# A selective scan whose outer products and sums are shared out anew between the engines

**Trace summary.** One profiled execution on the slowest core, in us unless ns is written; L12 is line 12 of the kernel. 1 busy time (PEld: TensorE's weight loads), 2 busy tenths in 40 slices (PEclk: granted clock), 3 DMA queues, 4 the chain that ended last, 5 costly groups with the idle time before them and its releaser, 6 DMA issues. The chain is left out here.

```text
span 5352.8 us, 40461 instructions
## 1 busy us (share of the span) xinstructions
PE 4902.7 (92%) x14496; PEld 2349.2 (44%) x14496; DVE 3251.4 (61%) x3534; ACT 1881.3 (35%) x2677; POOL 2309.7 (43%) x1219
## 2 busy tenths in 40 slices
PE   8998989999868899968789999999999999999998
PEld 4443234467536444423333444444444344457443
DVE  1663468756457322239999999999999722103522
ACT  1554620045322111125555555555555410002100
POOL 1003420000022000019999999999999742100421
PEclk8899999999989999989999999999999999999999
DMA  2001030000010121142116436444644320000001
GB/s 75 1 1 67 32 118 24 28 17 1 9 34 1 40 68 67 50 123 53 42 40 174 133 124 179 140 133 134 181 140 124 127 82 0 24 0 27 22 16 47
DMA packets 180006, 360.84 MB, mean 67 GB/s; under 512 B 21790, under 2 KB 56734, under 8 KB 175710
## 3 DMA queue, kind: packets, MB, share of 16 engines
q1 hardware_dynamic: 171742, 330.45, 20.4%
q0 software_dynamic: 8064, 27.80, 1.4%
HBM read 300.50 MB, written 57.67 MB: 67 GB/s over the span
## 5 line engine op out<-in xcount | busy, mean ns | idle before, releaser
L2851 POOL TENSOR_TENSOR l2scan_h<-l2scan_dtx,l2scan_Bb 128x1024 f32<-128x1024 f32 x512 | 1198.2, 2358 | 30.8 <-DMA l2scan_Bb<-l_bc 15.0
L2753 PE MATMUL l2scan_yp<-l2scan_h,ident 128*128 128x512 f32 x2048 | 971.5, 608 | 115.1 <-POOL l2scan_h L2876 101.1
L2820 ACT ACTIVATE l2scan_ring<-l2scan_dt,l2scan_A 128x512 f32<-128x512 f32 x1024 | 663.9, 681 | 639.4 <-DVE l2scan_h L2932 481.0
L2753 PEld LDWEIGHTS l2scan_yp<-l2scan_h,ident 128*128 128x128 f32 x2048 | 389.3, 193 | 639.4 <-issue 481.1
L2743 PE MATMUL l2scan_low_z<-state,l2scan_Wz 128*128 128x512 f32 x1024 | 476.6, 598 | 0.3
L2876 POOL TENSOR_TENSOR l2scan_h<-l2scan_h,l2scan_Cb 128x1024 f32<-128x1024 f32 x192 | 452.1, 2355 | 8.6 <-DVE l2scan_h L2921 0.9
L2411 PE MATMUL l2in_acc<-state,l2in_W 128*128 128x512 f32 x1024 | 444.9, 595 | 10.5 <-DMA l2in_W<-l_attn_in_x 10.5
L2932 DVE TENSOR_TENSOR l2scan_h<-l2scan_ring,l2scan_Cb 128x1024 f32<-128x1024 f32 (+1 forms) x384 | 394.3, 1041 | 6.1 <-DMA l2scan_Cb<-l_bc 0.7
L2921 DVE TENSOR_TENSOR_SCAN l2scan_ring<-l2scan_ring,l2scan_carry,l2scan_h 128x512 f32<-128x512 f32 x320 | 392.7, 1273 | 0.0
L2921 DVE TENSOR_TENSOR_SCAN l2scan_ring<-l2scan_ring,l2scan_h 128x512 f32<-128x512 f32 x320 | 373.3, 1212 | 5.5 <-POOL l2scan_h L2851 5.5
L2538 PE MATMUL l2scan_oacc<-l2scan_oy,l2scan_oW 128*128 128x512 f32 x768 | 353.1, 592 | 0.0
(11 more groups left out here) (409 smaller groups left out, 7538.2 us busy)
## 6 DMA issues: line engine op xcount, KB each, us to landing
l2scan_oy<-l_y SPq DMA_DIRECT2D x192, 512.0 KB, 4.9
l2scan_Wz<-l_attn_in_z SPq DMA_DIRECT2D x64, 512.0 KB, 3.6
l2scan_oW<-l_attn_out_w SPq DMA_DIRECT2D x192, 128.0 KB, 3.3
l_xc<-l2in_xc SPq DMA_DIRECT2D x16, 1024.0 KB, 4.8
l2scan_xc<-l_xc SPq DMA_DIRECT2D x64, 256.0 KB, 5.7
l2scan_Bb<-l_bc SPq DMA_DIRECT2D x128, 128.0 KB, 6.9
l2scan_Cb<-l_bc SPq DMA_DIRECT2D x128, 128.0 KB, 7.8
l_y<-l2scan_zs SPq DMA_DIRECT2D x64, 256.0 KB, 5.5
```

Of the source, the lines that this page charges most:

```text
L2753: last = t.matmul(yp[:, :], K.ident[:, :], h[:, st % SLOTS, j, :], start=g == 0 and j == 0, stop=g == NSG - 1 and j == SGR - 1)
L2820: a.activation(bank(st, j), dt[:, q % 2, :], ACT.Exp, scale=A[:, ct, n:n + 1]).then_inc(dA_ok, 1)
L2851: g_.tensor_tensor(h[:, st % SLOTS], dtx[:, None, :].to_broadcast([P, SGR, NT]), Bb[:, g * SGR:(g + 1) * SGR, :], ALU.mult).then_inc(dBx_o ...
```

**Old kernel.**

- time, median of 3 runs: 5355.45 us (5345.69 to 5359.83)
- the profiled execution, own time: 5354.56 us
- its span: 5352.8 us
- busy share of the span: TensorE (PE) 92%, VectorE (DVE) 61%, GpSimd (POOL) 43%, ScalarE (ACT) 35%
- mean of one GpSimd multiplication by C, 128x1024: 2355 ns
- mean granted TensorE clock: 0.961

**Computes.**

```python
dt = jax.nn.softplus(jnp.einsum('blr,dr->bdl', dt_r, dt_proj_w) + dt_bias[None, :, None])
A = -jnp.exp(A_log)
def step(h, inp):
    x_t, dt_t, B_t, C_t = inp
    dA = jnp.exp(dt_t[..., None] * A)
    dBx = dt_t[..., None] * B_t[:, None, :] * x_t[..., None]
    h = dA * h + dBx
    y = jnp.einsum('bdn,bn->bd', h, C_t)      # 16 states n for each channel d
    return (h, y)
...
y = (ys + D_param[None, :, None] * xc) * jax.nn.silu(z)
return jnp.einsum('bdl,hd->blh', y, out_proj_w)
```

**Patch.** Two of the eight pairs, marked T in MAKERS, get their dBx from TensorE: dtx is transposed once for each item, the values of B stand on the diagonals of 128x128 matrices, and the product of both is written into the ring's bank; dA then goes to SBUF. The sums over the states are made by transposing passes that add up in PSUM; ScalarE copies the sum, and TensorE turns it back. ScalarE writes D*x, which is added by four more passes of the same kind, where VectorE added it before. The last step is of kind W instead of Y. The gate z and the output projection share one PSUM bank and take turns over two items. The order of the loads is changed too (left out here, with the helpers that transpose and spread B once for each chunk).

```diff
 SGR = 2
 NSG = NS // SGR
-KINDS = "YWYWYWYY"
+KINDS = "YWYWYWYW"
+MAKERS = "PPPTPPPT"
...
 
-    HELD = 2
+    SHARE = (1, 1, 2, 1, 2, 1)
...
-        return (q - CT) * PIECES // 2 - (self.HELD if q % CT == 1 else 0)
+    def pieces(self, tile, i):
+        at = tile * PIECES + sum(self.SHARE[:i])
+        return range(at, at + self.SHARE[i])
...
-        Bb = s.sb("Bb", [P, NS, NT])
+        Bb = s.sb("Bb", [P, SGR * MAKERS.count("P"), NT])
...
+        ysb = s.sb("ysb", [P, BLOCKS, P])
+        BT = s.sb("BT", [P, BLOCKS, NS])
+        dtxT = s.sb("dtxT", [P, BLOCKS, P])
+        dg = s.sb("dg", [P, SGR * MAKERS.count("T"), BLOCKS, P])
         ring = s.ps("ring", [P, BANKS, NT])
-        yp = s.ps("yp", [P, NT])
-        low_z = s.ps("low_z", [P, NT])
-        oacc = s.ps("oacc", [P, NT])
+        yT = s.ps("yT", [P, BLOCKS, P])
+        small = s.ps("small", [P, NT])
+        big = s.ps("big", [P, NT])
...
-                    if q >= 2:
-                        t.wait_ge(z_ok, q - 1)
-                    elif q:
-                        t.wait_ge(dt_ok, q)
-                    t.matmul(low_z[:, :], Wdt[:, q % 2, :], ssm[:, c % 2, :], start=True, stop=True).then_inc(dt_ready, 1)
+                    if q:
+                        t.wait_ge(dx_ok, q)
+                    t.matmul(small[:, :], Wdt[:, q % 2, :], ssm[:, c % 2, :], start=True, stop=True).then_inc(dt_ready, 1)
 
                 def z_part(q, k0, k1):
                     if k0 == 0:
                         t.wait_ge(wz_in[q % 2], 16 * (q // 2 + 1))
-                        t.wait_ge(dt_ok, min(q + 2, ITEMS))
-                        if q == ITEMS - 1:
+                        if q:
                             t.wait_ge(z_ok, q)
+                        if q % 2 and q >= CT:
+                            t.wait_ge(proj.added, (q - CT) // 2 + 1)
                     x = cols(K.X, q // CT)
                     for k in range(k0, k1):
-                        last = t.matmul(low_z[:, :], Wz[:, q % 2, k, :], x[:, k, :], start=k == 0, stop=k == KT - 1)
+                        last = t.matmul(big[:, :], Wz[:, q % 2, k, :], x[:, k, :], start=k == 0, stop=k == KT - 1)
                     if k1 == KT:
...
+
+                def out_part(q, i):
+                    tile = (q - CT) // 2
+                    if i == 0:
+                        t.wait_ge(z_ok, q + 1)
+                    for n in proj.pieces(tile, i):
+                        proj.matmuls(t, n)
 
                 def total(st):
                     q, g = divmod(st, NSG)
                     wait_hC(t, st)
                     if g == 0 and q:
+                        t.wait_ge(copied, q)
+                    for j in range(SGR):
+                        for k in range(BLOCKS):
+                            last = t.matmul(yT[:, k, :], h[:, st % SLOTS, j, k * P:(k + 1) * P], K.ident[:, :], is_transpose=True,
+                                            start=g == 0 and j == 0 and k == 0, stop=g == NSG - 1 and j == SGR - 1 and k == BLOCKS - 1)
+                    last.then_inc(summed, 1)
+
+                def turn_rows(c):
+                    t.wait_ge(ssm_in[c % 2], 16 * (c // 2 + 1))
...
+                def turn_dtx(q):
+                    t.wait_ge(dtx_ok, q + 1)
+                    if q % CT == 0:
+                        t.wait_ge(bt_ok, q // CT + 1)
+                    t.wait_ge(dt_ok, q + 1)
+                    if q >= 2:
+                        t.wait_ge(y_ok, q - 1)
+                    for k in range(BLOCKS):
+                        last = t.transpose(small[:, k * P:(k + 1) * P], dtx[:, k * P:(k + 1) * P], K.ident[:, :])
+                    last.then_inc(dx_ready, 1)
+
+                def spread(st):
+                    q, g = divmod(st, NSG)
+                    t.wait_ge(dg_ok, q // CT + 1)
+                    t.wait_ge(dx_ok, q + 1)
+                    for j in range(SGR):
+                        i = SGR * MAKERS[:g].count("T") + j
+                        wait_bank(t, st, j)
+                        for k in range(BLOCKS):
+                            last = t.matmul(bank(st, j)[:, k * P:(k + 1) * P], dtxT[:, k, :], dg[:, i, k, :], start=True, stop=True)
+                    last.then_inc(dBxT_ok, 1)
+
+                def add_skip(q):
+                    t.wait_ge(skip_ok, q + 1)
+                    for k in range(BLOCKS):
+                        last = t.matmul(yT[:, k, :], u[:, k * P:(k + 1) * P], K.ident[:, :], is_transpose=True, start=False, stop=False)
+                    last.then_inc(skipped, 1)
+
+                def turn_back(q):
+                    t.wait_ge(copied, q + 1)
+                    t.wait_ge(dt_ok, min(q + 3, ITEMS))
+                    t.wait_ge(dx_ok, min(q + 2, ITEMS))
+                    if q:
                         t.wait_ge(y_ok, q)
-                    for j in range(SGR):
-                        last = t.matmul(yp[:, :], K.ident[:, :], h[:, st % SLOTS, j, :], start=g == 0 and j == 0, stop=g == NSG - 1 and j == SGR - 1)
-                    last.then_inc(summed, 1)
+                    for k in range(BLOCKS):
+                        last = t.transpose(small[:, k * P:(k + 1) * P], ysb[:, k, :], K.ident[:, :])
+                    last.then_inc(turned_back, 1)
...
                 dt_tile(0)
+                turn_rows(0)
+                turn_dtx(0)
                 for st in range(STEPS):
                     q, g = divmod(st, NSG)
+                    s16 = g + NSG * (q % 2)
+                    if g == 5 and q:
+                        turn_back(q - 1)
                     if g != 1 and st >= 2:
                         total(st - 2)
                     if g == 0 and st:
                         total(st - 1)
-                    if q >= CT and proj.before(q) + g < proj.before(q + 1):
-                        proj.matmuls(t, proj.before(q) + g)
+                    if st + 1 < STEPS and maker(st + 1) == "T":
+                        spread(st + 1)
                     if g == 1 and q + 1 < ITEMS:
                         dt_tile(q + 1)
-                    if g == 5:
+                    if g == 6 and q + 1 < ITEMS and (q + 1) % CT == 0:
+                        turn_rows((q + 1) // CT)
+                    if g == 7:
+                        add_skip(q)
+                    if g == 7 and q + 1 < ITEMS:
+                        turn_dtx(q + 1)
+                    if s16 in (1, 13):
                         z_part(q, 0, 3)
-                    if g == 6:
+                    if s16 in (2, 14):
                         z_part(q, 3, 6)
-                    if g == 7:
+                    if s16 in (3, 15):
                         z_part(q, 6, KT)
+                    if 5 <= s16 < 11 and q >= CT:
+                        out_part(q - q % 2, s16 - 5)
                 total(STEPS - 2)
                 total(STEPS - 1)
+                turn_back(ITEMS - 1)
...
+                def keep(q):
+                    a.wait_ge(summed, (q + 1) * NSG)
+                    if q:
+                        a.wait_ge(turned_back, q)
+                    a.activation(ysb[:, :, :], yT[:, :, :], ACT.Copy).then_inc(copied, 1)
...
+                def skip(q):
...
+                    a.wait_ge(l_ok, min(q + 2, ITEMS))
+                    a.wait_ge(dtx_ok, q + 1)
+                    a.activation(u[:, :], xc[:, q % 3, :], ACT.Copy, scale=Dp[:, ct:ct + 1]).then_inc(skip_ok, 1)
...
                 def gate(q):
                     a.wait_ge(z_ready, q + 1)
                     if q >= 2:
                         a.wait_ge(y_out[q % 2], 16 * (q // 2))
-                    a.activation(zs[:, q % 2, :], low_z[:, :], ACT.Silu).then_inc(z_ok, 1)
+                    a.activation(zs[:, q % 2, :], big[:, :], ACT.Silu).then_inc(z_ok, 1)
                     a.preload_act_table_set(LOG_EXP)
...
+                def keep_dtx(q):
+                    a.wait_ge(dx_ready, q + 1)
+                    if q:
+                        a.wait_ge(dBxT_ok, made("T", q * NSG - 1))
+                    a.activation(dtxT[:, :, :], small[:, :].rearrange("p (k d) -> p k d", d=P), ACT.Copy).then_inc(dx_ok, 1)
...
+                def diagonals(c):
...
+                    for g in range(NSG):
+                        if maker(g) == "P":
+                            continue
+                        for j in range(SGR):
+                            i, n = SGR * MAKERS[:g].count("T") + j, g * SGR + j
+                            for k in range(BLOCKS):
+                                last = a.activation(dg[:, i, k, :], K.ident[:, :], ACT.Copy, scale=BT[:, k, n:n + 1])
+                    last.then_inc(dg_ok, 1)
...
                 for st in range(STEPS):
                     q, g = divmod(st, NSG)
                     c, ct = divmod(q, CT)
                     if g == 0:
                         a.wait_ge(dt_ok, q + 1)
+                    if maker(st) == "T" and st >= SLOTS:
+                        a.wait_ge(summed, st - SLOTS + 1)
                     for j in range(SGR):
```

(110 more changed lines are left out.)

32 lines of the change are left out of this document (20 added, 12 removed).

**Effect.** New time over old: 1.0329, so slower.

The changed kernel takes 5534.43 us (median of 4 runs, 5517.32 to 5537.05), beside 5356.3 us of the kernel before in the same comparison: a ratio of 1.0329, 95% interval 1.0304 to 1.0355. It is 178 us slower. The profiled execution spans 5533.4 us, at a mean granted clock of 0.945.

The account below looks back on a forecast made before the run. VectorE's T steps wait for TensorE's program: 61 us a pair for 57.7, plus 82 us over 48 items; first chunk gains about 8, diagonals, start and end cost about 6. Sum: plus 80, 5435 us, range 5330 to 5500.

Parts of the forecast that it names:

- The savings: Scan: GpSimd, VectorE and TensorE each lose work; with overlap kept, an item would take 26.5 us instead of 28.8.
- small passes: TensorE in the scan: 34 of 66 passes stay and about 108 small ones of 0.11 to 0.13 us come.
- The first stall: Even items, step 3: VectorE waits 3.4 us, as TensorE's sums wait for ScalarE's copy behind exponentials and the gate.
- The second stall: Odd items, step 3: projection, sums, products, dt and gate take 25 us, VectorE needs 19.5; stall 5.4 us.
- The old pair at 57.7 us: Scan before the change: base time of two items, against which the forecast set 61 us for the changed pair.
- 6 with the diagonals: Outside the steady items: diagonals, start and end were to cost about 6 us together.
- The first chunk: Scan's first chunk, without projection: was to gain about 8 us.
- The strongest way to the other side: Scan: queues hide both stalls, GpSimd's 26.5 us set the item, 147 us gained, 5208 us; faster had chance 0.23.

**Why the prediction was right in its direction and wrong in its size.**

The forecast was 5435 us, 80 us slower than the kernel before; measured were 5534 us, 178 us slower. An item is 128 channels by 512 tokens, taken in eight steps from 0 to 7; an even and an odd item make a pair. Steps 3 and 7 are the T steps, for which TensorE makes the product dBx; a T wait is VectorE's wait for such a product.

**The main cause.** VectorE waits for the products that TensorE now makes for two of the eight pairs of states, 6.3 us an item, because in TensorE's fixed order they stand behind other work. It was shown twice. With these two pairs back on GpSimd, and the last step's multiplication by C back on VectorE, the kernel took 5394.5 us, 140 of the 178 us less. With all of the change's work kept and only TensorE's order altered, the products ahead of the sums, the gate's products a step later and three pieces of the projection behind the odd product, it took 5371.9 us, 163 us less. So it was not the amount of work, and not the speed of VectorE, GpSimd or ScalarE: no kind of instruction that both kernels have there became more than 10 ns slower in the mean. TensorE's passes did run slower behind its waits (635 ns in the mean for 595 in the gate's products); what this alone costs was not measured.

The Trainium skill states the rule behind it (PSUM — Partial Sum Buffer, Engine vs sequencer instructions): queues of ScalarE, VectorE and GpSimd are strictly first in, first out, and TensorE's products start and complete in program order. The trace agrees: in one odd item the product starts at 3245.53, right behind the projection and the sum that stand ahead of it in the program, while VectorE has been idle since about 3241.

**The savings were right, and the waits outweighed them.** The forecast had a pair of items at 52 to 53 us of VectorE's work; the trace of the changed kernel has, in the pair from 3199 to 3263 us, 52.5 beside 11.9 us of waits. It had small passes at 0.11 to 0.13 us; they start 0.11 us apart. (Its 26 to 27 us of TensorE's work an item go with 0.11; with 0.13 its own sum gives 28.7.) The three busy engines all lost work, and all three went idle.

**The first stall was right.** In even items TensorE can't begin the new sum before ScalarE has copied the old one, behind a gate with two table loads. Forecast 3.4 us, measured 3.33 in that pair and 3.4 in the mean away from the edges of the chunks. With a gate that needs no tables, its Silu left out, it fell to 1.84 us, and the kernel took 5461.7 us; what is left there is TensorE's own order, six of the gate's products and a sum ahead of the T product. The Trainium skill puts a switch of tables at 2.66 us with its drain (ScalarE: Activation LUTs, What ACT_TABLE_LOAD costs), which would make this gate, two switches and 0.6 us of work, about 5.9 us, an estimate from that page's figure. Here the gate took 3.2 us (from 3206.21 to 3209.42), two loads of 1.28 us and 0.6 us of work; the measurement decides.

**The second stall was a little too small.** Forecast 5.4 us for step 3 of the odd item, measured 5.9 in the mean and 6.45 in that pair, with 0.92 us for a late load of the projection in it, which no term held. Moving two pieces of the projection behind the product took 114 us off (5420.9 us), this wait down to 2.5 us and that of the odd step 7 to 0.1.

**The waits of step 7 were missing.** This is the step that failed: the forecast counted 8.8 us a pair for step 3 and, without a reason, nothing for step 7. There were 0.9 us in the even and 1.7 us in the odd item in the mean (0.84 and 1.31 in that pair). The even one was gone with the gate that loads no tables. In the odd item the pass that turns the finished sum back stands ahead: it waits for the next dt, TensorE idles 3.94 us, the next passes run at half clock, and the next product is late. The wait all but went when the pieces of the projection filled that idle time. It did not go when that pass was moved behind the product: the kernel then took 5565.5 us, 31 us more, as TensorE waited for the gate and for VectorE instead. So the place of that pass alone is not the cause.

**What the forecast lacked, in sum.** The old pair at 57.7 us was a fair base: from item 15 to 62, edges of the chunks included, an old pair takes 57.9 us in the mean. The new one takes 64.4 and not 61, so the loss is 153 us there, 3.3 us an item and not 1.7. The T waits of these items are 12.6 us a pair for 8.8: 2.6 more for step 7, 0.5 for the second stall, and 0.7 for the edges, where step 3 waits 8.5 to 10.5 us; at the edge with 10.45 us ScalarE makes the diagonals of B for 4.77 us ahead of the gate and the copy. Of the 98 us that the forecast of the total lacked, about 71 lie here, 12 in the first chunk, and 15 in the rest: 178 less 153 and 4 leaves 21 us for the start, the edge behind the first chunk and the end, for which it had 6 with the diagonals. At the start VectorE waits 18.63 us for the first T product, which stands behind products for the gate whose weights are still being loaded; with the T product first in its step that wait is gone.

**The first chunk did not gain.** Forecast minus 0.5 us an item, measured plus 0.28. The projection is missing there, but the T waits are not: 2.4 to 3.5 us at the steps where they stand in the pair from 2607 to 2667 us, 7.7 us a pair in the mean. TensorE, with less to do, waits there for GpSimd's last multiplication with C (4.34 us at 2615.52), and its granted clock is 0.50 from 2614 to 2620.

**The strongest way to the other side** was that the engines' queues run far enough ahead to hide both stalls, for 5208 us. Neither was hidden: a product for step 3 is asked for in step 2 of TensorE's program, behind that step's waits. Even with TensorE's order altered, an item stayed at 28.5 us for the 26.5 hoped for, with TensorE busy for 94%.

**What to carry to other kernels.**

When several engines are full at once, moving work between them creates a new wait for each product that changes its maker; work out for each of them what stands ahead of it in the new maker's program, and put what another engine needs next at the head of its step. Sum up the stalls of all steps, not of the largest ones only, and look at the start and at the edges of chunks by themselves. Here idle time of TensorE cost twice, since its next passes ran at half clock (1.91 us for 1.04).

**What the runs showed of the hardware.**

In the changed kernel TensorE's granted clock falls to 0.50, which is 1.2 instead of 2.4 GHz, around a stretch of 3.94 us without work, and the work that has come back begins at that level. The windows view of the changed kernel around the turning back at 3254.89; the field ahead of the last two is the clock:

```profile
3249.00:3251.00 2.00, 1.95 (x17) 1.67 (x15) 2.00 (x3) 0.99 (x2) 0.95 (x1) 1.00 0.00 0
3251.00:3254.00 3.00, 0.00 (x0) 0.00 (x0) 2.97 (x3) 0.31 (x1) 2.63 (x2) 1.00 0.00 0
3254.00:3256.00 2.00, 1.11 (x6) 1.15 (x7) 2.00 (x4) 1.78 (x3) 1.14 (x1) 0.75 0.00 0
3256.00:3258.00 2.00, 2.00 (x9) 1.74 (x8) 2.00 (x3) 0.94 (x3) 1.92 (x2) 0.50 0.00 0
```

TensorE is idle from about 3251 to 3254.9, the clock still reads 1.00 in that stretch, falls to 0.75 in the mean of the next two microseconds and to 0.50 in those after; from 3260 to 3262 it is 1.00 again. Eight transposing passes that take 1.04 us elsewhere take 1.91 there. Sums made of transposing passes cost 0.11 us for each 128x128 block of 32-bit numbers (eight in 0.87 us), in one pass where a product has two.
